# Head norm of a decoder layer: variance, guess and Newton step moved from VectorE to ScalarE

## The chip, the cores and the metric

The kernel runs on one core of one Trainium2 chip. A core has five engines, each with its own instruction stream: TensorE (matmuls, PE in the profile), VectorE (DVE), ScalarE (ACT), GpSimd (POOL) and SyncE (SP, which issues most DMAs). They meet only at semaphores: an instruction waits until a counter has reached a number, and raises another when it is done. Each engine works through its stream in order, so a waiting instruction holds everything behind it on its engine. The metric is the device time of one execution in microseconds (us); lower is better.

## The reference, cut to what matters

One decoder layer over a batch of 4 sequences of 512 tokens: differential attention with a head norm, a state-space scan over a second input, a mixture of experts, each followed by a layer norm. The change touches the head norm of the attention alone:

```python
p1 = attn_map(q[:, :, :, 0], k[:, :, :, 0])
p2 = attn_map(q[:, :, :, 1], k[:, :, :, 1])
p = p1 - lam * p2
o = jnp.einsum('bhqk,bkhe->bqhe', p, v)
rms = jax.lax.rsqrt(jnp.mean(o * o, axis=-1, keepdims=True) + EPS)
o = o * rms * subln_w
o = o * (1.0 - LAMBDA_INIT)
o = o.reshape(B, S, H * D)
return o @ out_w.T + out_b
```

## The kernel before

The program has three stages. The first prepares the inputs of the scan. The second, from about 190 to 1110 us, runs attention and the scan woven into each other. The third, from there to the end, is the experts. The change lies in the second stage.

That stage runs in 64 periods of some 13.8 us (`NM = 64`). A period `m` handles one 128-row query tile of one batch for one group of two heads. Four periods (the query tiles in the order 1, 2, 0, 3) make a round: one batch with one head group, 16 rounds in all; 4 rounds share one group's weights. In a period TensorE projects two of the eight blocks of a later round (`project`: two key blocks `kT`, four query blocks `qT`, two value blocks `v`, written to a single PSUM bank), computes the scores of two heads (`scores`), transposes their probabilities (`turn_probs`), multiplies by the values (`values`), transposes the normalised heads (`turn_heads`) and projects them out (`project_out`). Everything in fp32r is split into a high and a low part, so after nearly every matmul ScalarE writes the high part and VectorE the low part. The scan adds four pieces a period: `decay` on ScalarE (an exponential), `scan` on VectorE, two products on GpSimd.

The order of each engine's work is written out by hand, one loop over `p` per engine (lines 861, 1018 and 1192; period `m` is finished in loop turn `p = m + 1`). What matters here is the second half of a turn. On ScalarE: `squares` (sums of squares of the two heads), `decay`, the second `softmax` of the turn, `guess` (L960), `decay`, `turned_high` (L940), `scale_heads` (L968), `proj_high` (L910), `decay`. On VectorE: `row_max`, `variance` (L1137), `scan`, `combine`, `refine` (L1143), `accumulate` (L1161), `turned_low` (L1129), `scan`, `proj_low` (L1088). So the head norm of a period crosses between the engines four times: ScalarE's sums of squares, VectorE's variance (L1140), ScalarE's first guess of the inverse root by Ln (L962) and Exp (L965), VectorE's Newton step (L1148, L1152), ScalarE's scaling of the heads (L972).

Three links bear on the change. `project(r)` waits for `proj_lo` of block `r - 1`, since all blocks use one bank (L762). `scores` of a unit waits for `pt_lo` of two units before (L800). `turn_heads` waits for `head_done` (L834). Which block a period projects after its heads are scaled repeats over a round: a query block after periods 0 and 1, a value block after period 2, a key block after period 3 (period number modulo 4).

Of the kernel before, what the change touches and what calls it, by code (L numbers as in the profile page):

```python
# [21 lines left out]
ALU = mybir.AluOpType  # L22
ACT = mybir.ActivationFunctionType
# [461 lines left out]
NM = 4 * IT  # L485
# [44 lines left out]
def attend_and_scan(nc, d, s, ctx, place, banks, early):  # L530
# [9 lines left out]
    bias = sb("qk_bias", [P, G, 6])  # L540
# [8 lines left out]
    msq = sb("msq", [P, 2, 2])  # L549
    var = sb("var", [P, 2, 2])  # L550
    rms = sb("rms", [P, 2, 2])
    tmp = sb("rms_tmp", [P, 2])
    nrm = sb("nrm", [P, 2, 2])
    fac = sb("fac", [P, 2, 2])
# [11 lines left out]
    y = sb("y_sb", [P, 2, T])  # L566
# [24 lines left out]
    S = {n: ctx.enter_context(nc.semaphore(n)) for n in names}  # L591
# [289 lines left out]
    def scalar(act, F, stages=None, blocks=()):  # L881
# [46 lines left out]
        def softmax(u):  # L928
            wd = width(u)
            act.wait_ge(S["max_done"], u + 1)  # L930
            if u >= 2:
                act.wait_ge(S["pt_done"], u - 1)
            for m in range(2):
                to = psS[:, u % 2, 1, 0:wd] if m else prob[:, u % 2, 0:wd]
                ins = nc.scalar.activation(to, psS[:, u % 2, m, 0:wd], ACT.Exp,  # L935
                                           bias=negmax[:, u % 2, m:m + 1],
                                           accum_out=rowsum[:, u // 2 % TT, u % 2, m:m + 1])
            ins.then_inc(S["exp_done"], 1)

        def turned_high(u):  # L940
            nk = width(u) // P
            act.wait_ge(S["pt_done"], u + 1)
            if u >= 2:
                act.wait_ge(S["pv_done"], u // 2)
            nc.scalar.copy(pT[0][:, u % 2, 0:nk, :].rearrange("p k t -> p (k t)"), psS[:, u % 2, 0, 0:nk * P]) \
                .then_inc(S["pt_hi"], 1)
# [11 lines left out]
                                 scale=(0.5 * EPS) ** 0.5).then_inc(S["sq_done"], 1)  # L958

        def guess(m):  # L960
            act.wait_ge(S["var_done"], 2 * m + 2)
            nc.scalar.activation(rms[:, m % 2, :], var[:, m % 2, :], ACT.Ln, scale=2.0) \  # L962
                .then_inc(S["ln_done"], 1)
            act.wait_ge(S["ln_done"], m + 1)
            nc.scalar.activation(rms[:, m % 2, :], rms[:, m % 2, :], ACT.Exp, scale=-0.5) \  # L965
                .then_inc(S["guess_done"], 1)

        def scale_heads(m):  # L968

            for h in range(2):  # L970
                act.wait_ge(S["rms_step"], 2 * m + h + 1)
                ins = nc.scalar.activation(head[:, h, :], psPV[:, h, :], ACT.Copy,  # L972
                                           scale=fac[:, m % 2, h:h + 1])
            ins.then_inc(S["head_done"], 1)

        def heads_high(m):
            act.wait_ge(S["ot_done"], m + 1)
            if m > 0:
                act.wait_ge(S["out_done"], m)
            nc.scalar.copy(hT[0][:, :, :].rearrange("p r t -> p (r t)"), psO[:, :]).then_inc(S["ot_hi"], 1)  # L980

        def decay(i):
            b, r = divmod(i, CT * NS)
            state, ct = divmod(r, CT)
            if i > 0:
                act.wait_ge(S["scan_done"], i)
            if r in (0, 2):
                act.wait_ge(S[f"dt_loaded{r // 2}"], 16 * (b + 1))
            nc.scalar.activation(dA[:, :], dt[:, ct, :], ACT.Exp,  # L989
                                 scale=s["negA"][:, ct * NS + state:ct * NS + state + 1]) \  # L990
                .then_inc(S["dA_done"], 1)
# [26 lines left out]
        for p in range(NM + 2):  # L1018
            if 1 <= p <= NM:
                turned_high(2 * p - 1)  # L1020
            if p < NM:
                softmax(2 * p)
            if p >= 2:
                heads_high(p - 2)
            if p < NM:
                decay(4 * p + 1)
            if 2 * p + AHEAD < NPROJ:
                proj_high(2 * p + AHEAD)
            if 2 * p in W_AT:
                stage_high(W_AT[2 * p])  # L1030
            if 2 * p in VB_AT:
                vb_high(VB_AT[2 * p])
            if p % 16 == 2 and p < NM:
                stage_high(NSTAGE * (p // 16) + 10)
                stage_high(NSTAGE * (p // 16) + 11)
            if 1 <= p <= NM:
                squares(p - 1)
            if p < NM:
                decay(4 * p + 2)
                softmax(2 * p + 1)  # L1040
            if 1 <= p <= NM:
                guess(p - 1)
            if p == NM:
                early["scalar"](act)
            if p < NM:
                decay(4 * p + 3)
                turned_high(2 * p)
            if 1 <= p <= NM:
                scale_heads(p - 1)
            if p == 1:  # L1050
                act.wait_ge(F["y_stored"], 32 * B)
                for h in range(2):
                    act.wait_ge(F[f"dt_stored{h}"], 16 * B)
                    act.wait_ge(F[f"dtu_stored{h}"], 16 * B)
            if p % 16 == 1 and p < NM:
                stage_high(NSTAGE * (p // 16) + 8)
                stage_high(NSTAGE * (p // 16) + 9)
            if 2 * p + 1 + AHEAD < NPROJ:
                proj_high(2 * p + 1 + AHEAD)
            if 2 * p + 1 in W_AT:  # L1060
                stage_high(W_AT[2 * p + 1])
            if 4 * p + 4 < NPIECE:
                decay(4 * p + 4)

    def vector(dve, F, stages=None, blocks=()):
# [68 lines left out]
                                    f32(pT[0][:, u % 2, 0:nk, :].rearrange("p k t -> p (k t)")),  # L1134
                                    ALU.subtract).then_inc(S["pt_lo"], 1)

        def variance(m):  # L1137
            dve.wait_ge(S["sq_done"], 3 * m + 3)
            for h in range(2):
                nc.vector.tensor_scalar(var[:, m % 2, h:h + 1], msq[:, m % 2, h:h + 1],  # L1140
                                        nrm[:, m % 2, h:h + 1], None, ALU.add).then_inc(S["var_done"], 1)

        def refine(m):  # L1143

            dve.wait_ge(S["guess_done"], m + 1)
            for h in range(2):
                guess = rms[:, m % 2, h:h + 1]
                nc.vector.tensor_scalar(tmp[:, h:h + 1], guess, guess, var[:, m % 2, h:h + 1],  # L1148
                                        ALU.mult, ALU.mult).then_inc(S["var_step"], 1)
            for h in range(2):  # L1150
                dve.wait_ge(S["var_step"], 2 * m + h + 1)
                nc.vector.tensor_scalar(fac[:, m % 2, h:h + 1], tmp[:, h:h + 1], 1.5, rms[:, m % 2, h:h + 1],  # L1152
                                        ALU.subtract, ALU.mult).then_inc(S["rms_step"], 1)

        def heads_low(m):
            dve.wait_ge(S["ot_hi"], m + 1)
            nc.vector.tensor_tensor(hT[1][:, :, :].rearrange("p r t -> p (r t)"), psO[:, :],  # L1157
# [34 lines left out]
        for p in range(NM + 2):  # L1192
            if p < NM:
                row_max(2 * p)
            if 1 <= p <= NM:
                turned_low(2 * p - 1)
            if p < NM:
                scan(4 * p)
                combine(2 * p)
            if p >= 2:  # L1200
                heads_low(p - 2)
            if 2 * p + AHEAD < NPROJ:
                proj_low(2 * p + AHEAD)
            if 2 * p in W_AT:
                stage_low(W_AT[2 * p])
            if 2 * p in VB_AT:
                vb_low(VB_AT[2 * p])
            if p % 16 == 2 and p < NM:
                stage_low(NSTAGE * (p // 16) + 10)
                stage_low(NSTAGE * (p // 16) + 11)  # L1210
            if p < NM:
                scan(4 * p + 1)
                row_max(2 * p + 1)
            if p == NM:
                early["vector"](dve)
            if 1 <= p <= NM:
                variance(p - 1)
            if p < NM:
                scan(4 * p + 2)
                combine(2 * p + 1)  # L1220
            if 1 <= p <= NM:
                refine(p - 1)
            if p == NM + 1:
                early["norm"](dve)
            if p >= 2:
                accumulate(p - 2)
            if p < NM:
                turned_low(2 * p)
            if p % 16 == 1 and p < NM:
                stage_low(NSTAGE * (p // 16) + 8)  # L1230
                stage_low(NSTAGE * (p // 16) + 9)
            if p < NM:
                scan(4 * p + 3)
            if 2 * p + 1 + AHEAD < NPROJ:
                proj_low(2 * p + 1 + AHEAD)
            if 2 * p + 1 in W_AT:
                stage_low(W_AT[2 * p + 1])
# [1013 lines left out]
```

## Time and profile before

| | us |
|---|---|
| median of 3 runs (lowest, highest) | 1608.31 (1606.69, 1609.02) |
| the profiled execution | 1604.03 |
| its span, first to last instruction | 1601.9 |
| busy: TensorE, VectorE, ScalarE, GpSimd | 1392.0, 1295.8, 1046.5, 1137.5 |

The profile is one execution. Its page gives busy time by engine; the trace behind it gives every instruction with its start, its length and the idle time of its engine before it, with what ended that idle time. TensorE's busy time contains overlaps of one matmul with the next, so its gaps are read from the starts of its instructions and from the list of waits. The span leaves out 2.1 us around the first and last instruction. The profiled execution is 4.3 us below the median of the runs.

### The profile page before, as it was taken

The numbers are of one execution on the slowest core, as the hardware profiler recorded it, in microseconds if no ns is written. First come the engines' busy times: TensorE is split into PE (matmuls) and PEld (weight loads), VectorE is DVE, ScalarE is ACT, GpSimd is POOL, SyncE is SP. The second block draws the span as 40 slices with busy tenths as digits, with TensorE's granted clock in tenths as the row PEclk, the third lists the DMA queues.
The fourth block names the chain that finished last, engine by engine and source line by source line (L and its number), as shares of the span: only waits on it lengthen the run. The fifth ranks groups of instructions, "written<-read, shape, count | busy, mean of one in ns | idle before, by whom it ended". The sixth has DMA issues, their size and how long they took to land.

```text
span 1601.9 us, 23120 instructions
## 1 busy us (share of the span) xinstructions
PE 1392.0 (87%) x7536; PEld 1135.9 (71%) x7536; DVE 1295.8 (81%) x2377; ACT 1046.5 (65%) x2411; POOL 1137.5 (71%) x613
## 2 busy tenths in 40 slices
PE   5547699989899989899989899985579898998996
PEld 2114688878788978788878788874457676776784
DVE  5998688898888989899989898897558587586575
ACT  4887466666666657667657666764458567577474
POOL 1346489887889988899878799988586266266263
PEclk8768899999999999999999999998799999999998
DMA  6584555666856675765766765665442122212121
GB/s 210 174 288 159 179 140 142 172 172 152 213 145 141 167 193 150 207 163 127 184 171 176 183 164 140 145 187 105 120 137 80 33 93 73 70 51 66 34 67 60
DMA packets 130312, 225.50 MB, mean 141 GB/s; under 512 B 11704, under 2 KB 61376, under 8 KB 128656
## 3 DMA queue, kind: packets, MB, share of 16 engines
q1 hardware_dynamic: 120400, 188.36, 36.7%
q0 software_dynamic: 9792, 35.66, 14.3%
q8 instruction: 60, 0.98, 0.2%
q14 instruction: 60, 0.49, 0.1%
HBM read 145.99 MB, written 77.99 MB: 140 GB/s over the span
## 4 chain that ended last, share of the span: by engine, by line
PE 38%; DVE 24%; issue 12%; POOL 11%; ACT 8%; DMA 6%; SPq 1%; POOLq 0%; DVEq 0%; ACTq 0%
PE banks L598 10%; PE banks L600 9%; PE banks L599 9%; POOL act_buf L1969 6%; DMA x_lo<-scratch_xs 3%; DVE negmax L1111 3%; PE banks L1515 2%; DVE state L1171 2%; PE banks L1517 2%; PE banks L1516 2%; DVE prob L1125 2%; DVE qT_lo L1101 1%; DVE banks L412 1%; DVE banks L441 1%; ACT banks L935 1%
## 5 line engine op out<-in xcount | busy, mean ns | idle before, releaser
L1304 POOL TENSOR_TENSOR state<-state,Cn 128x1024 f32<-128x1024 f32 x100 | 244.7, 2447 | 73.0 <-DVE state L1171 72.4
L1969 POOL TENSOR_TENSOR act_buf<-act_buf,wb 128x512 f32<-128x512 f32 x128 | 165.6, 1295 | 171.8 <-ACT act_buf L1875 170.0
L1279 POOL TENSOR_TENSOR state<-dtu_sb,Bn 128x1024 f32<-128x1024 f32 x103 | 249.2, 2420 | 27.2 <-DMA Bn<-scratch_bc 25.4
L1171 DVE TENSOR_TENSOR_SCAN state<-banks,state 128x512 f32<-128x512 f32 x206 | 250.4, 1216 | 2.6 <-ACT banks L989 2.0
L989 ACT ACTIVATE banks<-dt_sb,negA 128x512 f32<-128x512 f32 x256 | 177.5, 693 | 91.2 <-DVE state L1171 72.8
L598 PE MATMUL banks<-x_hi,w_hi 128*128 128x512 f32 (+1 forms) x512 | 189.5, 370 | 47.2 <-DMA x_lo<-scratch_xs 14.0
L600 PE MATMUL banks<-x_hi,w_lo 128*128 128x512 f32 (+1 forms) x512 | 180.1, 352 | 0.0
L599 PE MATMUL banks<-x_lo,w_hi 128*128 128x512 f32 (+1 forms) x512 | 179.8, 351 | 0.0
L598 PEld LDWEIGHTS banks<-x_hi,w_hi 128*128 128x128 f32 x512 | 102.9, 201 | 68.5 <-issue 28.7
L2044 DVE TENSOR_TENSOR banks<-banks,act_buf 128x512 f32<-128x512 f32 x136 | 94.4, 694 | 48.4 <-PE banks L1517 24.6
L2034 DVE TENSOR_TENSOR hid_lo<-banks,hid_hi 128x512 fp32r<-128x512 f32 x136 | 93.7, 689 | 46.3 <-ACT hid_hi L1887 44.4
L1887 ACT CAST hid_hi<-banks 128x512 fp32r<-128x512 f32 x136 | 79.5, 584 | 61.5 <-DVE banks L2044 50.2
L1111 DVE TENSOR_REDUCE negmax<-banks 128x2 f32<-128x512 f32 (+3 forms) x128 | 103.9, 812 | 18.4 <-PE banks L807 17.8
L1309 POOL TENSOR_TENSOR y_sb<-y_sb,state 128x1024 f32<-128x1024 f32 x48 | 115.1, 2398 | 3.8
L600 PEld LDWEIGHTS banks<-x_hi,w_lo 128*128 128x128 f32 x512 | 103.1, 201 | 12.1
L598 PE MATMUL banks<-ow_hi,hT_hi 128*128 128x512 f32 x256 | 107.1, 418 | 5.3 <-DVE hT_lo L1157 5.2
L599 PEld LDWEIGHTS banks<-x_lo,w_hi 128*128 128x128 f32 x512 | 103.5, 202 | 8.9
L1515 PE MATMUL banks<-xl_hi,cw_hi 128*128 128x512 f32 x256 | 102.7, 401 | 3.0 <-ACT act_buf L1873 3.0
L935 ACT ACTIVATE prob<-banks,negmax 128x256 f32<-128x256 f32 (+3 forms) x128 | 67.5, 527 | 56.1 <-DVE negmax L1111 54.2
L1873 ACT ACTIVATE act_buf<-banks 128x512 f32<-128x512 f32 x136 | 81.6, 600 | 33.5 <-PE banks L1517 28.5
L1517 PE MATMUL banks<-xl_hi,cw_lo 128*128 128x512 f32 x256 | 101.9, 398 | 0.0
L1516 PE MATMUL banks<-xl_lo,cw_hi 128*128 128x512 f32 x256 | 101.7, 397 | 0.0
(226 smaller groups left out, 4590.1 us busy)
## 6 DMA issues: line engine op xcount, KB each, us to landing
scratch_y<-state POOLq DMA_DIRECT2D x52, 512.0 KB, 5.8
x_hi<-scratch_xs SPq DMA_DIRECT2D x32, 512.0 KB, 6.1
x_lo<-scratch_xs SPq DMA_DIRECT2D x32, 512.0 KB, 9.1
Cn<-scratch_bc SPq DMA_DIRECT2D x64, 256.0 KB, 3.7
Bn<-scratch_bc SPq DMA_DIRECT2D x64, 256.0 KB, 4.0
scratch_acc<-acc_sb SPq DMA_DIRECT2D x64, 256.0 KB, 2.1
wb<-scratch_wT SPq DMA_DIRECT2D x64, 256.0 KB, 3.2
acc_sb<-scratch_acc SPq DMA_DIRECT2D x48, 256.0 KB, 3.0
```

The source lines that it names most:

```text
L598: nc.tensor.matmul(out, at_l(lhs[0]), at_r(rhs[0]), start=start, stop=False)
L599: nc.tensor.matmul(out, at_l(lhs[0]), at_r(rhs[1]), start=False, stop=False)
L600: return nc.tensor.matmul(out, at_l(lhs[1]), at_r(rhs[0]), start=False, stop=stop)
L989: nc.scalar.activation(dA[:, :], dt[:, ct, :], ACT.Exp, scale=s["negA"][:, ct * NS + state:ct * NS + state + 1]) \
L1111: nc.vector.reduce_max(negmax[:, u % 2, :], psS[:, u % 2, :, 0:width(u)], AX.X, negate=True) \
L1171: nc.vector.tensor_tensor_scan(row, dA[:, :], row, 0.0, ALU.mult, ALU.add) \
L1279: nc.gpsimd.tensor_tensor(ring(k), dtu[:, 2 * h:2 * h + 2, :], Bn[:, state % NB, :].unsqueeze(1).broadcast_to([P, 2, T]), ALU.mult).then_i ...
L1304: nc.gpsimd.tensor_tensor(to, ring(k), Cn[:, state % NB, :].unsqueeze(1).broadcast_to([P, 2, T]), ALU.mult).then_inc(S["gated"], 1)
L1515: nc.tensor.matmul(out, at_l(lhs[0]), at_r(rhs[0]), start=start, stop=False)
L1516: nc.tensor.matmul(out, at_l(lhs[0]), at_r(rhs[1]), start=False, stop=False)
L1517: return nc.tensor.matmul(out, at_l(lhs[1]), at_r(rhs[0]), start=False, stop=stop)
L1969: nc.gpsimd.tensor_tensor(act_[:, N % 3, :], act_[:, N % 3, :], wb[:, E % 3, :], ALU.mult) \
```

## The change

VectorE's `variance` and `refine` go. `guess` on ScalarE now begins with two additions (Identity with a bias), one for each head. A new `refine` on ScalarE stands between `turned_high` and `scale_heads`: the square of the guess, the guess times -1.5, the square times the variance for each head, and the factor for each head as guess x (that product) - 1.5 x guess. Waits follow the data; nothing else moves.

```diff
         def guess(m):
+            act.wait_ge(S["sq_done"], 3 * m + 3)
+            for h in range(2):
+                nc.scalar.activation(var[:, m % 2, h:h + 1], msq[:, m % 2, h:h + 1], ACT.Identity,
+                                     bias=nrm[:, m % 2, h:h + 1]).then_inc(S["var_done"], 1)
             act.wait_ge(S["var_done"], 2 * m + 2)
             nc.scalar.activation(rms[:, m % 2, :], var[:, m % 2, :], ACT.Ln, scale=2.0) \
                 .then_inc(S["ln_done"], 1)
...
+        def refine(m):
+            y, less = rms[:, m % 2, :], nrm[:, m % 2, :]
+            act.wait_ge(S["guess_done"], m + 1)
+            nc.scalar.activation(tmp[:, :], y, ACT.Square).then_inc(S["var_step"], 1)
+            nc.scalar.activation(less, y, ACT.Copy, scale=-1.5).then_inc(S["var_step"], 1)
+            for h in range(2):
+                act.wait_ge(S["var_step"], 4 * m + (1, 3)[h])
+                nc.scalar.activation(tmp[:, h:h + 1], tmp[:, h:h + 1], ACT.Copy, scale=var[:, m % 2, h:h + 1]) \
+                    .then_inc(S["var_step"], 1)
+            for h in range(2):
+                act.wait_ge(S["var_step"], 4 * m + 3 + h)
+                nc.scalar.activation(fac[:, m % 2, h:h + 1], y[:, h:h + 1], ACT.Identity,
+                                     scale=tmp[:, h:h + 1], bias=less[:, h:h + 1]).then_inc(S["rms_step"], 1)
...
             if 1 <= p <= NM:
+                refine(p - 1)
                 scale_heads(p - 1)
...
-            if 1 <= p <= NM:
-                variance(p - 1)
             if p < NM:
                 scan(4 * p + 2)
                 combine(2 * p + 1)
-            if 1 <= p <= NM:
-                refine(p - 1)
```

ScalarE, end of period 38 (a period with a value block), before the change; `banks` is PSUM, `negA` is the decay, `pT_hi` the high part of the transposed probabilities:

```order
L935 ACTIVATE banks,rowsum<-banks,negmax 128x512
L962 ACTIVATE rms<-var 128x2
L965 ACTIVATE rms<-rms 128x2
L989 ACTIVATE banks<-dt_sb,negA 128x512
L945 CAST pT_hi<-banks 128x512
L972 ACTIVATE head<-banks,fac 128x256 x2
L925 CAST v_hi<-banks 128x512
```

ScalarE, the same place in the changed kernel, whose lines are numbered anew:

```order
L935 ACTIVATE banks,rowsum<-banks,negmax 128x512
L963 ACTIVATE var<-msq,nrm 128x1 x2
L966 ACTIVATE rms<-var 128x2
L969 ACTIVATE rms<-rms 128x2
L1007 ACTIVATE banks<-dt_sb,negA 128x512
L945 CAST pT_hi<-banks 128x512
L975 ACTIVATE rms_tmp<-rms 128x2
L976 ACTIVATE nrm<-rms 128x2
L979 ACTIVATE rms_tmp<-rms_tmp,var 128x1 x2
L983 ACTIVATE fac<-rms,nrm,rms_tmp 128x1 x2
L990 ACTIVATE head<-banks,fac 128x256 x2
L925 CAST v_hi<-banks 128x512
```

Two small instructions now stand ahead of the guess, and six between the cast of the probabilities and the scaling of the heads; the cast of the next projected block stands behind all of them.

VectorE, the same period before the change:

```order
L1140 TENSOR_SCALAR var<-msq,nrm 128x1 x2
L1171 SCALAR_TENSOR_TENSOR state_more<-banks,state_more 128x512
L1120 RECIPROCAL rinv<-rowsum 128x1
L1122 TENSOR_SCALAR coef<-rinv,neglam,rowsum 128x1
L1125 SCALAR_TENSOR_TENSOR prob<-banks,coef,prob 128x512
L1148 TENSOR_SCALAR rms_tmp<-rms,var 128x1 x2
L1152 TENSOR_SCALAR fac<-rms_tmp,rms 128x1 x2
L1164 TENSOR_TENSOR acc_sb<-banks,acc_sb 128x512
L1132 TENSOR_TENSOR pT_lo<-banks,pT_hi 128x512
```

VectorE, there in the changed kernel:

```order
L1172 SCALAR_TENSOR_TENSOR state_more<-banks,state_more 128x512
L1139 RECIPROCAL rinv<-rowsum 128x1
L1141 TENSOR_SCALAR coef<-rinv,neglam,rowsum 128x1
L1144 SCALAR_TENSOR_TENSOR prob<-banks,coef,prob 128x512
L1165 TENSOR_TENSOR acc_sb<-banks,acc_sb 128x512
L1151 TENSOR_TENSOR pT_lo<-banks,pT_hi 128x512
```

The accumulation and the low part of the probabilities follow `combine` directly.

ScalarE, the last period (63) in the changed kernel, where `rstd<-mvar` and `rstd<-rstd` are the first guess of the experts' stage:

```order
L963 ACTIVATE var<-msq,nrm 128x1 x2
L966 ACTIVATE rms<-var 128x2
L969 ACTIVATE rms<-rms 128x2
L1562 ACTIVATE rstd<-mvar 128x4
L1564 ACTIVATE rstd<-rstd 128x4
L975 ACTIVATE rms_tmp<-rms 128x2
```

There the experts' guess stands between the guess and the Newton step, as it stood between the guess and the scaling of the heads before.

## Rows read from the trace of the kernel before

**Rows 1.** The page, busy time, share of the span and instructions of each engine.

```profile
PE 1392.0 (87%) x7536; PEld 1135.9 (71%) x7536; DVE 1295.8 (81%) x2377; ACT 1046.5 (65%) x2411; POOL 1137.5 (71%) x613
```

**Rows 2.** Busy time by stretch (stretch, length, then engines, clock, DMA), middle of attention.

```profile
600.00:800.00 200.00, 194.01 (x1240) 169.83 (x1239) 179.68 (x354) 139.17 (x385) 174.11 (x84) 1.00 0.64 167
```

**Rows 3.** Waits of TensorE, 205 to 1060 us: total, times, longest.

```profile
PE banks L598 <- DVE qT_lo L1101: 9.6, 3, 3.2
PE banks L598 <- DVE pT_lo L1132: 8.2, 15, 1.5
PE banks L598 <- DMA x_lo<-scratch_xs: 6.1, 7, 1.6
```

**Rows 4.** Waits of ScalarE, 205 to 1060 us, for projected blocks.

```profile
ACT kT_hi L916 <- PE banks L600: 42.1, 18, 6.3
ACT qT_hi L921 <- PE banks L600: 31.5, 32, 2.6
ACT v_hi L925 <- PE banks L600: 5.9, 24, 0.3
```

**Rows 5.** Timeline of ScalarE, period 38: start, length, instruction, [idle before <- releaser].

```profile
753.88 0.20 ACT L962 ACTIVATE rms<-var 128x2 f32<-128x2 f32 x1
754.11 0.20 ACT L965 ACTIVATE rms<-rms 128x2 f32<-128x2 f32 x1
754.22 0.68 ACT L989 ACTIVATE banks<-dt_sb,negA 128x512 f32<-128x512 f32 x1
754.84 0.58 ACT L945 CAST pT_hi<-banks 128x512 fp32r<-128x512 f32 x1
755.80 0.84 ACT L972 ACTIVATE head<-banks,fac 128x256 f32<-128x256 f32 x2 [0.38 <-DVE fac L1152]
756.91 0.59 ACT L925 CAST v_hi<-banks 128x512 fp32r<-128x512 f32 x1 [0.26 <-PE banks L600]
```

**Rows 6.** Timeline of VectorE, period 38.

```profile
755.20 0.45 DVE L1148 TENSOR_SCALAR rms_tmp<-rms,var 128x1 f32<-128x1 f32 x2
...
755.81 0.68 DVE L1164 TENSOR_TENSOR acc_sb<-banks,acc_sb 128x512 f32<-128x512 f32 x1
756.41 0.68 DVE L1132 TENSOR_TENSOR pT_lo<-banks,pT_hi 128x512 fp32r<-128x512 f32 x1
...
758.13 0.67 DVE L1106 TENSOR_TENSOR v_lo<-banks,v_hi 128x512 fp32r<-128x512 f32 x1
```

**Rows 7.** Timeline of TensorE, after period 38: scores, turned heads, next projection.

```profile
757.15 0.39 PE L598 MATMUL banks<-kT_hi,qT_hi 128*128 128x256 f32 x1 [0.28 <-DVE pT_lo L1132]
...
758.53 0.60 PE L838 MATMUL banks<-ident,head 128*128 128x128 f32 x4
758.88 0.48 PE L785 MATMUL banks<-vb_rows,one_rows 128*128 128x512 f32 x1
```

**Rows 8.** Timelines of ScalarE, VectorE and TensorE, period 36: the query block.

```profile
730.33 0.69 ACT L921 ACTIVATE qT_hi<-banks,qk_bias 128x512 fp32r<-128x512 f32 x1 [1.02 <-PE banks L600]
731.05 0.75 DVE L1101 SCALAR_TENSOR_TENSOR qT_lo<-banks,qk_bias,qT_hi 128x512 fp32r<-128x512 f32 x1 [0.30 <-ACT qT_hi L921]
731.86 0.50 PE L598 MATMUL banks<-x_hi,w_hi 128*128 128x512 f32 x1
```

**Rows 9.** Timelines of ScalarE and TensorE, period 28: the query block there.

```profile
614.33 0.69 ACT L921 ACTIVATE qT_hi<-banks,qk_bias 128x512 fp32r<-128x512 f32 x1 [0.41 <-PE banks L600]
616.06 0.50 PE L598 MATMUL banks<-x_hi,w_hi 128*128 128x512 f32 x1
```

**Rows 10.** Timelines of VectorE and GpSimd, period 32: first low part of output weights.

```profile
671.46 2.57 DVE L1078 SCALAR_TENSOR_TENSOR ow_lo<-w_stage,subln,ow_hi 128x512 fp32r<-128x512 f32 x1 [0.33 <-ACT ow_hi L897]
671.10 2.38 POOL L1279 TENSOR_TENSOR state_more<-dtu_sb,Bn 128x1024 f32<-128x1024 f32 x1
```

**Rows 11.** The chain that ended last, 640 to 656 us: start, length, what.

```profile
641.09 4.48 DMA scratch_acc<-acc_sb
...
648.54 11.48 DMA x_lo<-scratch_xs
```

**Rows 12.** Timeline of ScalarE, the last period (63).

```profile
1108.16 0.20 ACT L962 ACTIVATE rms<-var 128x2 f32<-128x2 f32 x1 [6.65 <-DVE var L1140]
```

More of the change, by code:

```diff
@@ L1135, in turned_low @@
                                     ALU.subtract).then_inc(S["pt_lo"], 1)
[L1137 to L1153, printed above, removed]
         def heads_low(m):
```

## The prediction

> **What bounds the kernel now.** I read the page's busy times first, then the busy time by stretch, the waits of TensorE, and last the timelines of single periods. The page makes VectorE (81%) look fuller than ScalarE (65%) [rows 1], but that is an average over three stages. In the middle of attention, where the whole change lies, TensorE is busy for 194 of 200 us at the full granted clock (1.00, 2.4 GHz), VectorE for 180, ScalarE for 139 [rows 2]. TensorE's waits between 205 and 1060 us that bear on the change add up to 23.9 us: 9.6 for `qT_lo`, 8.2 for `pT_lo`, 6.1 for `x` [rows 3]. So attention is paced by TensorE, and a change on another engine counts only where it moves a release that TensorE stands at, or stands almost at. The waits for VectorE's `pT_lo` (15, one in nearly every round) are such a place. A second shows in no list of waits: TensorE starts its next projection at 758.88 us, and the `v_lo` that frees the bank ends at 758.80 [rows 6, 7]; in period 36 the same start is at 731.86 and `qT_lo` ends at 731.80 [rows 8]. The release comes just as TensorE arrives, so it has no slack at all.
>
> **What goes.** VectorE loses two additions and four Newton instructions a period. From the start of the four Newton instructions to the accumulation behind them is 755.81 - 755.20 = 0.61 us [rows 6], 0.15 each, so the two additions are about 0.3. Together 0.9 x 64 = 58 us of VectorE time. Of it only the 0.61 is in front of something that TensorE waits for: `pT_lo`.
>
> **What comes, on ScalarE.** The trace has no 128x1 ACTIVATE with a pointer operand, so I build it. A 128x2 one takes 0.20 us; one that depends on it starts 0.23 after it, an independent one 0.11 after it (754.11 to 754.22) [rows 5]. A pointer operand costs 0.10: 128x512 takes 0.59 without one [rows 5], 0.69 with one [rows 8]. Hence 0.30 with one pointer and 0.40 with two; issued back to back they take 0.20 and 0.30.
> - Ahead of Ln: 0.20 + 0.30 + 0.03 = about 0.5 us. Ln, Exp, the decay and the cast of the probabilities move back by 0.5.
> - Between cast and heads: square 0.23, first product 0.33, second product 0.20, two factors 0.30 each (the scaling stands in line behind the second), together about 1.35 us. The copy of the guess hides in the gap behind the square.
> So ScalarE gets 1.85 us a period, 118 us in all. Lower bound for the eight instructions: 0.11 each, 0.9 us. Upper bound: each like the scaling of a head with its pointer, 0.47 from 0.84 for two that overlap [rows 5], and every dependent step paid in full, about 3 us. I take 1.85, since the 0.20 row is the nearest.
>
> **What that does in each kind of period.**
> - Value block (period 2 of a round). Before, the cast ends at 755.42, the heads wait 0.38 for VectorE, and `v_hi` has only 0.26 of idle ahead of it [rows 5]. Now: cast at 755.34, square at 755.83, heads at 757.18, two head slots of 0.37, `v_hi` at 757.93 to 758.52. VectorE has been through with `accumulate` early, `pT_lo` starts at 755.95 instead of 756.41 (held by the later cast, so 0.46 of the 0.61 is gained), and then idles until 758.55; `v_lo` ends at 759.22 instead of 758.80. TensorE gains its wait for `pT_lo` (0.28) and then stands at the bank until 759.28: +0.4 against before. The gain is eaten four instructions later.
> - Query block, period 0 of a round. The heads move by about 1.4 as there (757.18 against 755.80), and the 1.02 us of idle ahead of `qT_hi` [rows 8] absorbs that but for 0.3 to 0.4. VectorE already waited for `qT_hi` (0.30) and TensorE stood at `qT_lo`, so +0.3 passes through. In periods 12, 28 and 44 the idle is only 0.41 [rows 9]: there qT_hi would start at about 615.2 instead of 614.33 and VectorE, which did not wait, ends about 0.7 later; TensorE's start at 616.06 moves by 0.7.
> - Key block and the second query block. Of ScalarE's idle time ahead of blocks, 42.1 us in 18 waits stand ahead of `kT_hi` [rows 4], over 2 us each; the second query block is in between, with 31.5 us in 32 waits over both kinds. I take 0 for both, with +0.3 as the upper bound in the three periods behind 12, 28 and 44.
> - Periods 0, 16, 32, 48 put two weight casts between the heads and the query block, and TensorE waits over 3 us for `qT_lo` [rows 3]. The casts come 1.35 later, but the first `ow_lo` on VectorE takes 2.57 us, and it ends 0.54 after GpSimd's product (671.10 + 2.38 = 673.48) does [rows 10]; one that starts at 672.8 ends at the same time. So 0, not 4 x 1.35 = 5.4; that stays as the upper bound. The Trainium skill ("SBUF — State Buffer", section "SBUF: two separate sides") says that GpSimd and a VectorE instruction with two SBUF inputs lock a shared port pair for a whole instruction, first come first served. The trace agrees (2.57 us); by the rule alone the term is 0 too, and the same rule gives the third rival below.
> - The waits for `x` (6.1 us, 7 times): on that chain stands the store of the accumulator, 4.48 us, and then 11.48 us for `x_lo` [rows 11]. `accumulate` comes 0.61 earlier, so in periods 15, 31, 47 the block arrives about 0.6 earlier.
> - `turn_heads`: heads end at 755.80 + 0.84 = 756.64, TensorE needs them at 758.53 [rows 5, 7]: 1.89 of slack, against 1.3 of delay. Holds, with 0.5 to spare.
> - The end: the wait of 6.65 us for the variance goes [rows 12], but the last Newton step stands behind the experts' guess in the order, which needs VectorE's statistics that held the variance up. I take 0 (bounds -0.9, VectorE's share gone, and +0.7, which is 1.35 less 0.61).
>
> **Sum.** Value blocks: 9 rounds x 0.4 = 3.6 (the 3 rounds in front of a weight change have a later wait of TensorE that swallows it, the 3 with the `x` wait count below, the last round projects nothing). Query blocks: 8 x 0.3 = 2.4, and 3 x 0.7 = 2.1. `x`: -3 x 0.6 = -1.8. Together +6.3 us on the profiled 1604.0, hence 1610.3. That execution lies 4.3 below the median of 1608.3; I add the same to the median: 1614.6, about +0.4%.
>
> **Rivals.**
> 1. VectorE's relief is what counts: faster. Then the 15 waits for `pT_lo` shrink by 0.46 each where they are that long (12 short ones of 0.28 and three of 1.5: 4.7 us) and the 7 for `x` by up to 0.6 (3.5), about -8: 1600. It needs the added chain to be about 0.4 shorter than I built it, so that `v_hi` no longer reaches the bank late. For it: ScalarE has 61 us free in 200 [rows 2]. Against: only 0.26 of them stands ahead of `v_hi`. The Trainium skill ("Perfetto Trace Analysis", section "Optimizing Scalar/DVE Operations") advises this direction, moving work to ScalarE if VectorE is saturated. VectorE's 180 of 200 come near that, and if the rule holds this rival's 1600 is the result. Chance 0.13.
> 2. No change: the additions cost what the relief gives. With the chain 0.25 shorter, value blocks give +0.15, query blocks 0, the three tight ones +0.45: +1.4 +1.4 - 1.8 = about +1: 1609. Chance 0.17.
> 3. The port. In rounds with weight splits a low part of weights stands right behind the delayed query block. Where it now asks just after GpSimd has begun its next product, it waits another 2.4 us; six such periods, each costing TensorE perhaps 1 us after its slack: +6 more, 1621. Chance 0.15.
> 4. The heads come too late. If the chain is over 0.5 us longer than built, TensorE stops at `turn_heads` in nearly all periods; at the upper bound (1.15 longer) some 0.65 x 55 periods on top: +36 and more, 1650. Chance 0.05.
> The forecast itself has 0.50.
>
> **How the numbers follow.** The measurement of this kernel can tell about 0.2% (3.2 us) from no change, so slower begins at 1611.5 and faster ends at 1605.1. Slower: 0.50 + 0.15 + 0.05, less 0.06 for the low edge of the forecast: 0.64. Faster: rival 1 and a little of rival 2: 0.15. Same: 0.21. The forecast's own range is 1610 to 1620; the 8-in-10 range reaches into rival 1 and over rival 3: 1603 to 1625.
>
> **What would show it.** In the new profile: `v_hi` starts about 1 us later after the cast of the probabilities and without idle before it; VectorE waits for `v_hi` ahead of `v_lo`; TensorE's wait for `pT_lo` is gone or shorter and a wait for `v_lo` or `qT_lo` stands in its place; `ow_lo` in period 32 ends where it did. VectorE's busy time falls by some 50 us and ScalarE's rises by more. Wrong would be: small ACTIVATEs well off 0.3 us, a wait of TensorE for the heads, or value and query blocks without any new wait behind them.

## The result and the profile after

The changed kernel takes 1616.4 us (median of 20 runs, 1604.7 to 1623.2), the kernel before 1607.1 us (20 runs on the same chips). The ratio is 1.0052, 95% interval 1.0036 to 1.0067: slower by half a per cent.

Busy time on the page, and the stretch that answers to [rows 2]:

```profile
PE 1395.5 (86%) x7536; PEld 1137.8 (70%) x7536; DVE 1243.0 (77%) x1993; ACT 1139.6 (70%) x2923; POOL 1137.5 (70%) x613
...
615.00:815.00 200.00, 187.45 (x1170) 163.80 (x1169) 161.57 (x254) 149.85 (x467) 169.13 (x81) 0.97 0.62 160
```

VectorE lost 52.8 us, ScalarE gained 93.1 [rows 1]. VectorE's relief did not reach TensorE: it is busy for 187 of 200 us, where it was 194 (some 5 us of the difference are one long wait for `x` in this execution, see below). What it waits for, 205 to 1060 us (total, times, longest), against [rows 3]:

```profile
PE banks L598 <- DVE qT_lo L1120: 14.4, 15, 3.2
PE banks L598 <- issue: 10.5, 3, 3.7
PE banks L598 <- DMA x_lo<-scratch_xs: 8.5, 5, 5.0
PE banks L785 <- DVE v_lo L1125: 7.3, 14, 0.5
PE banks L598 <- DVE pT_lo L1151: 4.0, 4, 1.1
```

The wait for `pT_lo` is halved (8.2 to 4.0), a wait for `v_lo` that was not there (7.3) has come, and `qT_lo` grew from 9.6 to 14.4. The line `issue` names no releaser; the next section finds it. Period 38 shows how the waits moved. ScalarE, VectorE, TensorE, against [rows 5 to 7]:

```profile
765.00 0.47 ACT L963 ACTIVATE var<-msq,nrm 128x1 f32<-128x1 f32 x2
...
766.47 0.58 ACT L945 CAST pT_hi<-banks 128x512 fp32r<-128x512 f32 x1
766.95 0.20 ACT L975 ACTIVATE rms_tmp<-rms 128x2 f32<-128x2 f32 x1
767.04 0.19 ACT L976 ACTIVATE nrm<-rms 128x2 f32<-128x2 f32 x1
767.17 0.62 ACT L979 ACTIVATE rms_tmp<-rms_tmp,var 128x1 f32<-128x1 f32 x2
767.70 0.65 ACT L983 ACTIVATE fac<-rms,nrm,rms_tmp 128x1 f32<-128x1 f32 x2
768.26 0.81 ACT L990 ACTIVATE head<-banks,fac 128x256 f32<-128x256 f32 x2
768.97 0.57 ACT L925 CAST v_hi<-banks 128x512 fp32r<-128x512 f32 x1
```

```profile
767.08 0.69 DVE L1151 TENSOR_TENSOR pT_lo<-banks,pT_hi 128x512 fp32r<-128x512 f32 x1
...
769.58 0.69 DVE L1125 TENSOR_TENSOR v_lo<-banks,v_hi 128x512 fp32r<-128x512 f32 x1 [0.68 <-ACT v_hi L925]
```

```profile
769.20 0.60 PE L838 MATMUL banks<-ident,head 128*128 128x128 f32 x4
770.33 0.50 PE L785 MATMUL banks<-vb_rows,one_rows 128*128 128x512 f32 x1 [0.52 <-DVE v_lo L1125]
```

From the start of the cast of the probabilities to `v_hi` it was 2.07 us [rows 5] and is 2.50, with no idle time left ahead of `v_hi`. VectorE idles 0.68 for it, and TensorE stands 0.52 at the bank. The heads came in time, but only just (768.26 + 0.81 = 769.07, wanted at 769.20). A round of four periods (scores of period 36 to those of 40) is 55.60 us, where it was 55.05.

That is +0.55 in a round where no weights change and `x` is in time. Other rounds pay less: with the waits for `x` out of the way (e10 against e11 below) the 14 rounds from the second to the fifteenth cost 0.46 on average, 6.5 of the 9 us. The rest is not placed; period 32 alone differs by up to 7 us from one profiled execution to another. The list also holds a line that needs its own explanation, `issue: 10.5, 3`. The kernel before has it too, as the largest wait of all, and the prediction passed over it:

```profile
PE banks L598 <- issue: 11.3, 3, 3.9
```

The experiments showed that it is worth more than the change itself.

### The profile page after: what moved, and what is told of

It reads as the page before. It is cut to its first block, busy times and chain, and to the rows that moved or that the text cites. A ratio compares the mean times of both kernels' runs of the same rounds, so it can differ in the third digit from the quotient of the medians.

```text
span 1617.6 us, 23248 instructions
## 1 busy us (share of the span) xinstructions
PE 1395.5 (86%) x7536; PEld 1137.8 (70%) x7536; DVE 1243.0 (77%) x1993; ACT 1139.6 (70%) x2923; POOL 1137.5 (70%) x613
## 4 chain that ended last, share of the span: by engine, by line
PE 29%; DVE 24%; ACT 20%; issue 12%; POOL 10%; DMA 4%; SPq 0%; POOLq 0%; DVEq 0%; ACTq 0%
PE banks L598 6%; PE banks L600 6%; PE banks L599 6%; POOL act_buf L1966 5%; DVE negmax L1130 3%; PE banks L1512 3%; PE banks L1514 2%; PE banks L1513 2%; ACT banks L935 2%; DVE qT_lo L1120 2%; DVE state L1172 2%; ACT banks L1007 2%; DMA x_lo<-scratch_xs 2%; ACT prob L935 2%; DVE banks L412 1%
```

## A stall that the prediction did not look at

The kernel before, at the first key block after a change of weights (period 28; the same in 12 and 44). VectorE, GpSimd, SyncE's queue, the transfer of `x_lo` (KB, us to landing), TensorE:

```profile
582.04 2.85 DVE L1073 SCALAR_TENSOR_TENSOR w_lo<-w_stage,w_hi 128x512 fp32r<-128x512 f32 x1
...
581.95 2.39 POOL L1304 TENSOR_TENSOR state<-state,Cn 128x1024 f32<-128x1024 f32 x1
...
584.92 0.55 SPq L620 DMA_DIRECT2D w_stage<-in_w  x1
585.51 0.62 SPq L691 DMA_DIRECT2D acc_sb<-scratch_acc  x1
586.18 0.99 SPq L636 DMA_DIRECT2D x_hi<-scratch_xs  x1
587.21 0.63 SPq L636 DMA_DIRECT2D x_lo<-scratch_xs  x1
...
x_lo<-scratch_xs SPq DMA_DIRECT2D x1, 512.0 KB, 8.9
...
596.18 0.38 PE L598 MATMUL banks<-x_hi,w_hi 128*128 128x256 f32 x1 [3.89 <-issue]
```

Read it upwards from TensorE. It starts at 596.18; `x_lo`, issued at 587.21, lands 8.9 later at 596.11. The load of `x` stood in SyncE's queue behind a load of weights, which waits for the buffer that `w_lo` frees at 584.89. And `w_lo`, which takes as little as 0.68 us elsewhere in this trace, took 2.85, because it asked 0.09 us after GpSimd had begun a product. After the stall TensorE is slow as well. Busy times by stretch; the clock is the third value from the end:

```profile
592.30:596.10 3.80, 0.00 (x0) 0.00 (x0) 3.73 (x11) 2.53 (x8) 3.72 (x3) 1.00 1.04 307
596.10:599.60 3.50, 3.42 (x17) 3.45 (x18) 0.47 (x1) 0.00 (x0) 3.50 (x2) 0.54 1.11 343
599.60:604.00 4.40, 4.39 (x34) 4.00 (x34) 2.31 (x5) 2.31 (x6) 3.01 (x2) 0.98 0.51 168
```

Having stood still for 3.8 us, it gets a granted clock of 0.54 for 3.5 us, about its lower level (1.2 GHz): matmuls that elsewhere start 0.12 us apart start 0.21 apart. From scores to scores these three periods take 20.67, 20.14 and 20.88 us; with the stall gone (e6 below) 15.04, 15.02 and 15.02. That is 5.1 to 5.9 each, 16.6 together, one per cent of the kernel, and VectorE came 0.09 us too late for the gap.

The changed kernel misses the gap too, by 0.45:

```profile
583.73 2.49 DVE L1092 SCALAR_TENSOR_TENSOR w_lo<-w_stage,w_hi 128x512 fp32r<-128x512 f32 x1
...
583.28 2.39 POOL L1301 TENSOR_TENSOR state<-state,Cn 128x1024 f32<-128x1024 f32 x1
...
597.35 0.36 PE L598 MATMUL banks<-x_hi,w_hi 128*128 128x256 f32 x1 [3.38 <-issue]
```

So the change neither brought nor cured the stall; it only moved the sides. Relative to the scores, GpSimd's product begins 0.44 later (583.28 - 581.36 against 581.95 - 580.47), as TensorE's wait for `pT_lo` at these scores fell from 1.54 to 1.05 and the scores came that much sooner. But `w_lo`, behind the delayed `v_lo`, asks 0.80 later.

## The experiments

The change has two halves, the variance and the Newton step; the guess itself (Ln and Exp) stood on ScalarE before as well, though the title names it with them. The theories: A, the loss is ScalarE's serial chain, which delays its cast of the next projected block beyond its idle time there; B, it goes with the number of instructions on ScalarE; C, the heads come too late for TensorE already; D, VectorE's relief has a worth of its own; P, the three stalls of the last section, found after e2 and e3, decide; Q, its rival, the stalls belong to the transfers themselves. Ratios are against the kernel before.

**e1: the variance alone.** The two additions go to ScalarE, the Newton step stays on VectorE.

```
 guess(m), ScalarE:   + act.wait_ge(S["sq_done"], 3 * m + 3); two ACTIVATEs for var
 vector(), VectorE:   - variance(p - 1)
```

> Only the variance moves to ScalarE; the Newton step stays on VectorE. Theory A (the cost of the change is that ScalarE's serial chain delays its cast of the next projected block until the block's bank is freed after TensorE has arrived; the delay counts only where it exceeds ScalarE's idle time ahead of the cast): 0.5 us ahead of the logarithm are mostly absorbed, because the heads wait 0.38 us for VectorE anyway; the round of four periods stays at 55.06 us (the whole change: 55.60) and the ratio is 0.999 to 1.001. Theory B (cost goes with the number of instructions that ScalarE gets, additive: two of eight): a quarter to a third of the loss, about +0.14%, round 55.2. Theory D (VectorE's relief is worth something by itself): two additions less on VectorE, ahead of the scan and not of pT_lo, so under 0.1% faster.

Measured: 0.9978 (0.9954 to 1.0001), round 55.08. No loss: of the 0.5 us more on ScalarE, 0.38 go into the time for which the heads waited anyway [rows 5]. A holds; B's share of the loss (round 55.2) does not show.

**e2: the Newton step alone.** The variance goes back to VectorE.

```
 guess(m), ScalarE:   - wait for sq_done and the two ACTIVATEs for var
 vector(), VectorE:   + variance(p - 1)
```

> Only the Newton step moves to ScalarE; the variance stays on VectorE. Theory A: the chain between the cast of the probabilities and the heads is still 1.32 us, but the 0.5 us ahead of the logarithm are gone, so v_hi comes about 0.5 earlier than in the whole change: value block v_lo ends at about TensorE's arrival, and VectorE's relief (pT_lo 0.4 to 0.6 earlier) is kept in part. Round about 54.9 us, waits for x about 0.6 shorter in three places; about -4 us, ratio 0.9975 (0.996 to 0.9995). Theory B (cost by number of instructions, six of eight): +0.38%, round 55.45. The two differ in sign.

Measured: 0.9876 (0.9853 to 0.9899), 1588.2 us, round 54.89. The sign and the round are A's, the size (20 us) is five times A's 4. So two halves, neither of which loses, together lose half a per cent. Starts of the scores show where the surplus lies: e2 is 2.6 us ahead of the kernel before at period 12 and 8.3 at 13; 9.3 at 28 and 14.5 at 29; 13.2 at 44 and 19.1 at 45. In period 28 the rows are

```profile
573.22 0.68 DVE L1088 SCALAR_TENSOR_TENSOR w_lo<-w_stage,w_hi 128x512 fp32r<-128x512 f32 x1
...
573.30 2.87 POOL L1305 TENSOR_TENSOR state<-state,Cn 128x1024 f32<-128x1024 f32 x1
...
575.18 0.54 SPq L636 DMA_DIRECT2D x_hi<-scratch_xs  x1
...
583.22 0.36 PE L598 MATMUL banks<-x_hi,w_hi 128*128 128x256 f32 x1
```

Here `w_lo` asks 0.08 ahead of GpSimd's product and takes 0.68; now the product is the long one (2.87). `x` is issued 4.0 us after the scores instead of 5.7, and TensorE doesn't wait.

**e3: no Newton step at all.**

```
 scale_heads(m):   - wait for rms_step               + wait for guess_done
                   - scale=fac[:, m % 2, h:h + 1]    + scale=rms[:, m % 2, h:h + 1]
 vector():         - refine(p - 1)
```

> The Newton step is left out altogether (with its sign): the heads are scaled by the first guess; the variance stays on VectorE. So neither engine has the six or four instructions. It measures VectorE's relief without any chain on ScalarE. Theory A: TensorE's waits for pT_lo (15 in the kernel before, 8.2 us) shrink by 0.43 in each round and by 0.6 in the long ones, nothing takes their place, heads come earlier: round about 54.6 us, about -8 us, ratio 0.995. Rival (the relief is worth nothing, the waits for pT_lo only move to another place such as qT_lo): ratio 0.999 to 1.001, round 55.0. If the relief is worth 0.5% here, the change lost about 1.0% on ScalarE and got half of it back.

Measured: 0.9852 (0.9825 to 0.9878), round 54.51. The round is as expected, the ratio is not (0.995): again the three stalls are gone or small (`w_lo` 1.11 us, asked 0.5 ahead of the product), and their worth comes on top. In the common rounds the relief without the chain is worth 0.54 us; the change turns it into a loss of 0.55.

**e4: the value block ahead of the heads.** In the change, ScalarE casts `v_hi` before it scales the heads.

```
 scalar(), period 2 of a round:   refine(p - 1)
 +    proj_high(2 * p + 1 + AHEAD)
      scale_heads(p - 1)
 -    proj_high(2 * p + 1 + AHEAD)
```

> The whole change, but in period 2 of each round (value block) ScalarE casts the projected block ahead of scaling the heads instead of behind. Theory A: the new wait of TensorE for v_lo at its bank (0.5 to 0.7 us in each round) goes, and part of it comes back as a wait of TensorE for the heads, which come 0.6 us later: round about 55.3 us instead of 55.60, about 3 us less than the whole change, ratio against before 1.003 (1.001 to 1.0045). Theory B (ScalarE's load, not the order): as the whole change, 1.005. Theory C (it is the heads at turn_heads that are late already): worse than the whole change, about 1.009, with a wait for the heads in every round.

Measured: 1.0019 (1.0001 to 1.0037), round 55.27. The wait for `v_lo` is gone, one for the heads has come, as A has it:

```profile
PE banks L838 <- ACT head L990: 3.6, 15, 0.3
```

The same load in another order costs less: against B. It costs less and not more with later heads: against C.

**e5: the chain without the relief.** VectorE keeps six like instructions on numbers that nothing reads.

```
 vector():   + same_variance(p - 1) ahead of the scan, + same_refine(p - 1) behind combine
```

> The whole change, but VectorE keeps six small instructions a period of the same kinds in the same places, on numbers that nothing reads: the chain on ScalarE is there, VectorE's relief is not. Theory A (in the common rounds the relief of 0.4 us at pT_lo is eaten anyway at the bank of the value block): as the whole change or up to 2 us more, ratio against before 1.005 to 1.0065, round of four periods 55.6 to 55.7 us. Theory D (the relief is worth about 0.5 us a round even here, so that without it the chain costs double): round 56.0 us or more, ratio 1.010. Theory P (three places, periods 12, 28 and 44, cost about 5.8 us each when the low part of the weights on VectorE misses a gap between two products of GpSimd) expects the long low part (about 2.5 to 2.9 us) in all three, as in the whole change, so nothing new from there.

Measured: 1.0052 (1.0029 to 1.0075), round 55.58: as the whole change. Theory D falls: beside the chain, what the relief does is move the wait; without it TensorE waits for `pT_lo` again and not for `v_lo`:

```profile
PE banks L598 <- DVE qT_lo L1120: 13.4, 14, 3.2
PE banks L598 <- issue: 10.8, 3, 3.8
PE banks L598 <- DVE pT_lo L1151: 8.5, 15, 1.6
```

**e6 and e7: the load of `x` first, in the three places.** SyncE issues the first half of `x` ahead of the weight load; e6 is the kernel before, e7 the change.

```
 sync(), p in (11, 27, 43):
 +    sp.wait_ge(S["proj_done"], 2 * p + 9)
 +    load_x(sp, p // 4 + 2, 0)
      if 2 * p + 1 in W_AT:
          load_stage(sp, W_AT[2 * p + 1] + 2)
 sync(), p in (12, 28, 44):   - the same load
```

> The kernel before with one edit: in three periods (11, 27, 43) SyncE issues the load of the first half of the next x ahead of the weight load that waits for the low part on VectorE, instead of behind it. Theory P: in the kernel before TensorE stands 3.6 to 3.9 us in periods 12, 28 and 44 for this half of x, and runs at half clock for 2 to 4 us after it, because its load is issued 5.7 us after the scores begin, behind a weight load that waits for a low part of 2.86 us; with the edit it is issued at about +0.5, the low part is still 2.86 us long, and the stall goes with the slow stretch: about 5.8 us each, -15 to -18 us, ratio 0.990. Rival Q (the stall belongs to the transfers, 8 to 11 us long whenever they are issued, or to something else in this period): under 0.2%, ratio 0.998 to 1.002. The round between weight changes stays 55.06 us under both.

> The whole change with the same edit of SyncE's order in three periods. Theory P: the changed kernel has the same three stalls (3.4 to 3.7 us and a slow stretch), so it gains the same: ratio against before 0.994 to 0.996, and against the kernel before with this edit still about 1.005, since the common rounds (55.60 against 55.06) and the other places are untouched. Rival Q: 1.005 against before, as without the edit.

Measured: e6 0.9917 (0.9887 to 0.9947), e7 0.9939 (0.9917 to 0.9961). The stall is gone in all six places with `w_lo` as long as ever; in e6:

```profile
575.96 2.84 DVE L1077 SCALAR_TENSOR_TENSOR w_lo<-w_stage,w_hi 128x512 fp32r<-128x512 f32 x1
...
574.60 0.54 SPq L636 DMA_DIRECT2D x_hi<-scratch_xs  x1
...
585.96 0.36 PE L598 MATMUL banks<-x_hi,w_hi 128*128 128x256 f32 x1
```

So the place in SyncE's queue carries the stall, not the length of the transfer alone. Rival Q falls. The gain of 13 us in e6 is below the 16.6 of the three places; its interval reaches 18. Between the two kernels the change still costs something, 1.0036 by the medians (1597.3 / 1591.6) and 1.0022 by the two ratios; each kernel's runs spread over 13 to 15 us, so this pair does not size it, and e10 and e11 do.

**e8: e2 with three periods as in the change.** The variance is on ScalarE in 3 of 64 periods.

```
 guess(m), ScalarE:   + if m in (10, 26, 42): the variance here
 vector():            variance(p - 1)  ->  only where p not in (11, 27, 43)
```

> Only the Newton step on ScalarE (ratio 0.9876), but in three of the 64 periods (11, 27, 43) the variance is on ScalarE too, as in the whole change. Theory P: there the low part of the weights asked 2.02 us after the scores began and got in 0.06 to 0.1 us ahead of GpSimd's next product (2.08 to 2.13); with the variance on ScalarE it asks at about 2.4, misses the gap and takes about 2.5 us, so x is issued 2 us later, TensorE stands over 3 us and loses its clock in all three places: +12 to +17 us, ratio 0.996 (0.994 to 0.999). Theory A alone (delay of the value block where its slack is used up): three times 0.2 to 0.4 us, at most 1.2 us, ratio 0.988.

Measured: 0.9981 (0.9963 to 1.0000). Three delays of 0.33 us give back 17 us of e2's 20. In the profiles 13.4 of it lie in the three periods (16.19, 21.45 and 20.66 us, in e2 14.96, 14.98 and 14.97); period 32 with its unsteady wait for `x` took 21.20 against 16.19 besides. The gap is missed again:

```profile
578.39 2.50 DVE L1093 SCALAR_TENSOR_TENSOR w_lo<-w_stage,w_hi 128x512 fp32r<-128x512 f32 x1
...
577.94 2.39 POOL L1310 TENSOR_TENSOR state<-state,Cn 128x1024 f32<-128x1024 f32 x1
...
592.21 0.55 PE L598 MATMUL banks<-x_hi,w_hi 128*128 128x256 f32 x1 [3.58 <-issue]
```

In period 12 TensorE was held only 0.63 us after the same delay (`x` issued at 6.15 there too): how long the transfer takes decides with it.

**e12: the weight block ahead of the value block.** The kernel before, three periods.

```
 scalar(), p in (11, 27, 43):   stage_high(W_AT[2 * p + 1]) ahead of proj_high(2 * p + 1 + AHEAD)
 vector(), p in (11, 27, 43):   stage_low(W_AT[2 * p + 1]) ahead of proj_low(2 * p + 1 + AHEAD)
```

> The kernel before, but in three periods (11, 27, 43) the two parts of the weight block are taken ahead of the two parts of the value block, on ScalarE and on VectorE. It tests by itself what theory P says of the low part: in the kernel before it asks 1.57 us after the scores begin, 0.09 after GpSimd's next product has begun (1.48), and takes 2.86. Asked for at about 1.1, it should stand ahead of that product, take about 1.1 us or less and end at about 2.1 instead of 4.43; x is issued at about 3.4 instead of 5.7, the stall and the slow stretch go (-5.8 each), and the value block, now behind it, costs TensorE about 1 us in each of the three places: -12 to -15 us, ratio 0.991 (0.990 to 0.994). If GpSimd has nothing to do with the length of the low part, it stays 2.86, x gains 0.5 us at most and the value block is 2.4 us later: ratio 1.003 or more.

Measured: 0.9907 (0.9880 to 0.9934). Asked for 0.5 ahead of the product, `w_lo` takes 1.09 instead of 2.85 and the value block pays 0.76:

```profile
577.00 1.09 DVE L1075 SCALAR_TENSOR_TENSOR w_lo<-w_stage,w_hi 128x512 fp32r<-128x512 f32 x1
...
575.16 2.38 POOL L1283 TENSOR_TENSOR state<-dtu_sb,Bn 128x1024 f32<-128x1024 f32 x1
577.50 2.83 POOL L1308 TENSOR_TENSOR state<-state,Cn 128x1024 f32<-128x1024 f32 x1
...
578.74 0.50 PE L785 MATMUL banks<-vb_rows,one_rows 128*128 128x512 f32 x1 [0.76 <-DVE v_lo L1108]
```

```
                 w_lo asks  product starts  w_lo takes  x issued  period
 before             1.57         1.49          2.85       5.71     20.14
 after              2.37         1.92          2.49       6.14     20.43
 e5, no relief      1.92         1.48          2.51       5.71     21.26
 e8, three late     2.36         1.92          2.50       6.15     21.45
 e2, Newton only    2.03         2.12          0.68       4.00     14.97
 e3, no Newton      1.57         2.10          1.11       3.97     15.28
 e12, weights first 0.99         1.50          1.09       3.37     15.54
 e6, x first        1.57         1.49          2.84       0.21     15.02
```

The Trainium skill ("SBUF — State Buffer", section "SBUF: two separate sides") has it that of a GpSimd instruction that reads SBUF and a VectorE instruction with two SBUF inputs whichever starts first holds the shared ports to its end. The table agrees: 2.5 to 2.9 us where the product starts first, 0.68 to 1.1 where `w_lo` does.

**e9, e10, e11: the load of `x` first in every round**, in e2, in the change and in the kernel before. The edit is that of e6 at every `p % 4 == 3`, so that it also comes ahead of the accumulator's load.

> Only the Newton step on ScalarE, and SyncE issues the first half of x one period end earlier in every round, ahead of the accumulator load (and of the weight load in three of them). Theory P with its sequel (waits for x in periods 16, 32 and 48, of 1 us in some runs and 4 to 5 us with a slow stretch in others, have the same cause: the load of x is issued 4 to 6 us after the scores begin, behind another load): the waits for x go; against Newton alone (0.9876) another 3 to 10 us less, ratio 0.984 (0.980 to 0.987). Rival Q (the transfers set it): 0.9876, no further gain.

> The whole change with the same edit in every round. With the large waits for x gone from all kernels, what is left of the change is its cost in the common rounds: 0.54 us in each of some 12 to 14 rounds, 6 to 8 us against the kernel before with the same edit: about 1.0045 against it (theory A). By a theory in which the 0.5% of the change came from the large waits, 1.000 against it. Against the kernel before without the edit about 0.990.

> The kernel before with the same edit in every round: the three stalls of period 12, 28, 44 gone (0.9917 for these alone), and the waits for x as well: ratio 0.986 (0.982 to 0.990). It is the other end of the comparison with the whole change and with Newton alone: by theory A Newton alone is about 3 us faster than this kernel with the edit in both (0.998), not 1.2%, since the rest of its 1.2% were the three stalls.

Measured: e9 0.9846 (0.9819 to 0.9873), e10 0.9927 (0.9901 to 0.9953), e11 0.9876 (0.9848 to 0.9904). With the stalls out of all three, the change costs 1594.7 / 1587.3 = 1.0047, as A said (1.0045); the Newton step alone gains 1581.7 / 1587.3 = 0.9965, 5.6 us where A said 3. Rounds are 55.59 (e10), 55.05 (e11) and 54.87 (e9). Periods 16, 32 and 48, which took 15.4 to 22.3 us in the profiles without this edit, take 14.5 to 15.3 in all three: the early issue takes the long waits for `x` away too. TensorE's waits in e11, then in e10:

```profile
PE banks L598 <- DVE pT_lo L1136: 15.5, 23, 2.7
PE banks L598 <- DVE qT_lo L1105: 9.7, 3, 3.2
PE banks L598 <- DMA x_lo<-scratch_xs: 2.9, 3, 1.2
```

```profile
PE banks L598 <- DVE qT_lo L1124: 13.8, 14, 3.2
PE banks L789 <- DVE v_lo L1129: 7.7, 15, 0.5
PE banks L598 <- DVE pT_lo L1155: 4.3, 4, 1.1
```

No line `issue` is left. e9, at 1581.7 us, is the fastest version: 1.5% under the kernel before.

## Why the prediction was right, and where not

The time (1614.6 for 1616.4), the sign and the mechanism held: ScalarE's chain delays the cast, and TensorE stands at the bank. Against the kernel before, +6.3 us were forecast and +9.3 measured. One term of the sum failed (`x`), several were mis-sized, and a stall larger than the whole change was overlooked.

That the sum came this close is in part luck. Period by period, e10 against e11 gives in the prediction's terms: eleven value blocks at 0.34, 3.8 us, the three with `x` among them; the three ahead of a weight change -0.3 each and the last -0.5; eight query blocks at 0.2, 1.6; the three tight ones at 0.53, 1.6; the end +0.6. That is 6.2 for 6.3, with misses that cancel. Luck too is that the change left all three stalls standing (17.4 us in its profile, by e7's periods, for 16.6): e2, a half of it, ended them, and the whole change without them is faster than the kernel before (e7, 0.9939).

- **The chain.** Built at 0.30 and 0.40 us for one and two pointers; over the attention stage `var` takes 0.288, the product 0.295, the factor 0.372. From `pT_hi` to `v_hi` it came out 0.43 longer, where the prediction's own times make it 0.52; its "about 1 us later after the cast", among the signs, was a slip. The chain itself is right.
- **Value block, +0.4 x 9.** Scores to scores, TensorE gains 0.44 where it waited for `pT_lo` and loses 0.78 at the next bank: +0.34. Right, and e1 to e5 show each half. **Query block, +0.3 x 8:** +0.2. **The tight ones, +0.7 x 3:** +0.49, +1.82 (the port, below) and +0.50.
- **Weight casts at 0:** the three waits for `qT_lo` of 3.2 us are unchanged. Right.
- **Heads in time, "with 0.5 to spare".** They are, but with 0.13 to spare in the periods with a value block, where it was 1.89. The prediction set the delay of 1.3 against the slack and left out that TensorE, freed at `pT_lo`, arrives 0.44 sooner. So its fourth rival began at a chain some 0.1 too long, not 0.5; that it stayed away was luck. In e4, with the heads 0.6 later, TensorE does wait for them.
- **`x`, -0.6 x 3.** This step failed: no gain shows. With the waits for `x` gone (e10 against e11) these three rounds lose 0.37 to 0.40 like other value blocks; with them, the wait follows something else. Period 32 to 33 took 15.4 to 16.4 us in four of the first ten profiled kernels and 21 to 22.3 in six, with and without the change. In the profiled execution of the change it was a long one, +6.8 us against the kernel before. That execution is 15.7 us longer; without the 6.8 it is 8.9, near the 9.3 of the medians:

```profile
662.68 0.55 PE L598 MATMUL banks<-x_hi,w_hi 128*128 128x256 f32 x1 [4.99 <-DMA x_lo<-scratch_xs]
```

- **The end, 0 within -0.9 to +0.7.** Not settled: from the scores of period 63 to the last heads the change takes 1.74 us more in its profile, 0.64 in e10 against e11 and nothing in e7 against e6, and the stretch varies from 24.9 to 29.3 us over the profiles.
- **The third rival (the port, 2.4 us, TensorE perhaps 1).** In one of the places it came, at `w_lo` in period 30: 2.94 us, and +1.82 for TensorE. But its price was far too low where `x` stands behind the weights: 5.1 to 5.9 us, for the stall and the slow clock after it. The kernel before was already paying it three times.
- **The first rival (relief wins, 1600, "if the chain were about 0.4 shorter").** e2 is this case: a chain 0.33 to 0.5 shorter ahead of `v_lo`. It gave 1588, not 1600, as the rival was priced from `pT_lo` and `x` alone; with the stalls out on both sides (e9 against e11) the gain is 5.6, near its 8. The rest stood in the wait list in one line, `issue: 11.3, 3`. The prediction's 23.9 us of waits leave it out, as a wait with no named releaser.

What stays open: what makes the wait for `x` in period 32 long or short when its load is issued late. Early issue ends it (e9 to e11); which of the transfers around it decides otherwise, no run shows.

## What to carry to other kernels

Work moved to an idle engine costs what it delays in that engine's queue: 61 free us in 200 did not help, as the 0.26 us ahead of one cast was all that counted there. Two halves that each fit the slack need not fit together, so measure them apart; here the half was worth more than the whole. A change that frees the engine setting the pace also brings it sooner to every other meeting point, so take that gain off each slack. Before pricing tenths of a microsecond, account for each long stall in the list of waits, one without a named releaser above all, and follow it back through the DMA queue: a load that could go at once should not stand behind one that waits.

## Not expected of the hardware

- A 0.1 us shift between VectorE and GpSimd was worth 5 to 6 us: 2.2 us of waiting for the ports, 2 us later issue of `x`, over 3 us of TensorE standing still, then a granted clock of 0.54 for 3.5 us.
- Moving six small instructions decided these places. With TensorE's wait for `pT_lo` (1.54, 1.05, 0.92 us before, after and in e2) the start of GpSimd's product after the scores moved too (1.49, 1.92, 2.12), and `w_lo` asked at 1.57, 2.37 and 2.03. That the one shift makes the other is argued, not tested.
